# Score blocks built from differences of keys, with row maxima added once per couple of heads

### Which function is being tuned?

```python
def _attention(x, ctx, wq, wk, wv, wo, wob):
    def split_heads(t):
        b, n, _ = t.shape
        return t.reshape(b, n, HEADS, D_HEAD).transpose(0, 2, 1, 3)
    q = split_heads(x @ wq)
    k = split_heads(ctx @ wk)
    v = split_heads(ctx @ wv)
    sim = jnp.einsum('bhid,bhjd->bhij', q, k) * SCALE
    attn = jax.nn.softmax(sim, axis=-1)
    out = jnp.einsum('bhij,bhjd->bhid', attn, v)
    b, h, n, d = out.shape
    out = out.transpose(0, 2, 1, 3).reshape(b, n, h * d)
    return out @ wo + wob
```

### What was edited?

Block 0 of a couple is built as before. Block s > 0 is no longer begun anew: the matmuls add (K of block s - K of block s-1) times Q to what the banks hold from block s-1. So the row maxima, added in block 0, stay in all four. The 384 differences of keys (K_step) are made at the eviction of the keys: ScalarE copies columns 0 to 383 out of PSUM, VectorE subtracts them from columns 128 to 511, ScalarE rounds the result to the high part KD, and GpSimd writes the low part into KLO. VectorE's own write of KLO shrinks to 128 columns. The idle matmuls read the rounded tile of ones that exists anyway (`ones_r`, fp32r) in place of a bf16 tile of zeros. To make room, xhat holds one batch in place of two (the second batch's rows of the first layer are normalised later, and each normalisation waits for the transpose of the one before), and two small mask tiles lie in K_step's room.

```diff
-        xhat = sb("xhat", [128, NT, C])
+        xhat = sb("xhat", [128, TB, C])
...
+        KD = sb("KD", [128, 2, T - 128], f32r)
+        K_step = sb("K_step", [128, 2, T - 128])
...
-            pool.memset(steady[:, :], 0.0).then_inc(steady_zeroed, 1)
+            pool.memset(ones_r[:, :].bitcast(f32), 1.0).then_inc(ones_written, 1)
...
+            def key_steps_lo(c):
+
+                pool.wait_ge(kd_hi, c + 1)
+                pool.tensor_tensor(QK[:, c % RING, KLO, 128:T], K_step[:, c % 2, :], KD[:, c % 2, :].bitcast(f32),
+                                   ALU.subtract).then_inc(kd_lo, 1)
...
                     key_sum(c, 1)
+                    if c + 1 < COUPLES:
+                        key_steps_lo(c + 1)
...
             def normalise_rows(nth_ln, b):
                 act.wait_ge(ln_rstd, nth_ln)
+                if nth_ln > 1:
+                    act.wait_ge(ln_turned, nth_ln - 1)
...
             def k_out(c):
                 act.wait_ge(k_ready, c + 1)
+                if c >= 2:
+                    act.wait_ge(kd_lo, c - 1)
+                act.activation(K_step[:, c % 2, :], ps[:, X_BANK, 0:T - 128], ACT.Copy)
                 act.activation(QK[:, c % RING, KHI, :], ps[:, X_BANK, :], ACT.Copy).then_inc(k_hi, 1)
+
+            def key_steps_hi(c):
+                act.wait_ge(k_cut, c + 1)
+                act.activation(KD[:, c % 2, :], K_step[:, c % 2, :], ACT.Copy).then_inc(kd_hi, 1)
...
                     exps(c, 1)
+                    if c + 1 < COUPLES:
+                        key_steps_hi(c + 1)
...
             def k_rest(c):
                 dve.wait_ge(k_hi, c + 1)
-                dve.tensor_tensor(QK[:, c % RING, KLO, :], ps[:, X_BANK, :], QK[:, c % RING, KHI, :].bitcast(f32),
-                                  ALU.subtract).then_inc(k_lo, 1)
+                dve.tensor_tensor(QK[:, c % RING, KLO, 0:128], ps[:, X_BANK, 0:128],
+                                  QK[:, c % RING, KHI, 0:128].bitcast(f32), ALU.subtract)
+                dve.tensor_tensor(K_step[:, c % 2, :], ps[:, X_BANK, 128:T], K_step[:, c % 2, :], ALU.subtract).then_inc(k_cut, 1)
...
-                    pe.matmul(ps[:, bank, :].rearrange("p (n r) -> p n r", n=TB), steady[:, :],
-                              steady[:, :].unsqueeze(1).to_broadcast([128, TB, 128]), start=True, stop=True)
+                    pe.matmul(ps[:, bank, :].rearrange("p (n r) -> p n r", n=TB), ones_r[:, :],
+                              ones_r[:, :].unsqueeze(1).to_broadcast([128, TB, 128]), start=True, stop=True)
...
             def scores(c, s):
...
+                if s == 1:
+                    pe.wait_ge(kd_lo, c + 1)
                 q = QK[:, c % RING, :, :]
-                keys = slice(s * 128, (s + 1) * 128)
-                for n, (k_part, q_part) in enumerate(((KHI, QHI), (KHI, QLO), (KLO, QHI))):
+                low = q[:, KLO, s * 128:(s + 1) * 128]
+                high = q[:, KHI, 0:128] if s == 0 else KD[:, c % 2, (s - 1) * 128:s * 128]
+                for n, (k_part, q_part) in enumerate(((high, QHI), (high, QLO), (low, QHI))):
                     for e in range(2):
                         own = slice(D * e, D * e + D)
-                        pe.matmul(ps[:, S0 + e, :], q[own, k_part, keys], q[own, q_part, :], start=n == 0, stop=False)
-                for e in range(2):
-                    own = slice(D * e, D * e + D)
-                    mm = pe.matmul(ps[:, S0 + e, :], ones_r[own, :], QM[own, c % 2, :], start=False, stop=True)
+                        mm = pe.matmul(ps[:, S0 + e, :], k_part[own, :], q[own, q_part, :], start=n + s == 0,
+                                       stop=n == 2 and s > 0, skip_group_check=True)
+                if s == 0:
+                    for e in range(2):
+                        own = slice(D * e, D * e + D)
+                        mm = pe.matmul(ps[:, S0 + e, :], ones_r[own, :], QM[own, c % 2, :], start=False, stop=True,
+                                       skip_group_check=True)
                 mm.then_inc(s_ready, 1)
```

More of the change, by code:

```diff
@@ L110, in decoder_stack_kernel @@
         tri_bf = sb("tri_bf", [128, 128], bf16)
-        ones_row = sb("ones_row", [1, 128])
-        steady = sb("steady", [128, 128], bf16)
         ctxT = sb("ctxT", [CE, B * S])
@@ L135, in decoder_stack_kernel @@
         QHI, QLO, KHI, KLO = range(4)
+        KD = sb("KD", [128, 2, T - 128], f32r)
+        K_step = sb("K_step", [128, 2, T - 128])
+        flat_K_step = K_step.rearrange("p r k -> p (r k)")
         QM = sb("QM", [128, 2, T], f32r)
         ones_r = sb("ones_r", [128, 128], f32r)
+        ones_row = ones_r[0:1, :].bitcast(f32)
         ones_c = sb("ones_c", [128, D])
@@ L193, in decoder_stack_kernel @@
         rden0 = sb("rden0", [128, TB * G0])
-        tm8 = sb("tm8", [1, B, T], u8)
-        tmr = sb("tmr", [1, B, T], bf16)
+        tmr = flat_K_step[0:1, 0:T].bitcast(bf16).rearrange("p (b t) -> p b t", b=B)
+        tm8 = flat_K_step[0:1, T:T + T // 2].bitcast(u8).rearrange("p (b t) -> p b t", b=B)
         onehot = sb("onehot", [1, 128], bf16)
@@ L209, in decoder_stack_kernel @@
         setup_done, zeroed_b = sem("setup_done"), sem("zeroed_b")
-        steady_zeroed = sem("steady_zeroed")
+        ones_written = sem("ones_written")
         dve_step, pool_step, pad_written = sem("dve_step"), sem("pool_step"), sem("pad_written")
@@ L228, in decoder_stack_kernel @@
         w_hi, w_lo = sem("w_hi"), sem("w_lo")
-        k_ready, k_hi, k_lo = sem("k_ready"), sem("k_hi"), sem("k_lo")
+        k_ready, k_hi, k_cut = sem("k_ready"), sem("k_hi"), sem("k_cut")
+        kd_hi, kd_lo = sem("kd_hi"), sem("kd_lo")
         q_ready, q_hi, q_lo = sem("q_ready"), sem("q_hi"), sem("q_lo")
@@ L595, in _ @@
             pool.memset(Vpad[:, TB:NT, :, :], 0.0).then_inc(zeroed_v, 1)
-            pool.memset(ones_row[:, :], 1.0).then_inc(setup_done, 1)
             pool.memset(ones_c[:, :], 1.0).then_inc(setup_done, 1)
-            pool.memset(ones_r[:, :].bitcast(f32), 1.0).then_inc(setup_done, 1)
             pool.memset(mcol[:, :, :], 0.0).then_inc(setup_done, 1)
@@ L617, in _ @@
             fill0.rest()
+            key_steps_lo(0)
             ahead = Filler(tail(-1), zero_blocks(0))
@@ L650, in normalise_rows @@
                 act.wait_ge(ln_rstd, nth_ln)
+                if nth_ln > 1:
+                    act.wait_ge(ln_turned, nth_ln - 1)
                 for n in range(b * TB, (b + 1) * TB):
-                    ins = act.activation(xhat[:, n, :], x[:, n, :], ACT.Identity, bias=shift[:, n:n + 1],
+                    ins = act.activation(xhat[:, n % TB, :], x[:, n, :], ACT.Identity, bias=shift[:, n:n + 1],
                                          scale=rstd[:, n:n + 1])
@@ L905, in sums_out @@
                 act.activation(Osb, ps[:, O_BANK, :], ACT.Copy).then_inc(o_copied, 1)
-            for b in range(B):
-                normalise_rows(b + 1, b)
+            normalise_rows(1, 0)
             act.wait_ge(consts_loaded, 32)
@@ L915, in _ @@
                 q_out0(u)
+                if u == 0:
+                    normalise_rows(2, 1)
             fill = Filler(early())
@@ L937, in _ @@
             q_out(0)
+            key_steps_hi(0)
             k_out(1)
@@ L1344, in _ @@
             ahead = Filler(tail(-1))
-            dve.wait_ge(setup_done, 6)
+            dve.wait_ge(setup_done, 4)
             dve.wait_ge(sel_done, 2)
@@ L1393, in _, with idle_ones @@
         def _(pe):
-            def zeros(bank, count):
+            def idle_ones(bank, count):
                 for _ in range(count):
-                    pe.matmul(ps[:, bank, :].rearrange("p (n r) -> p n r", n=TB), steady[:, :],
-                              steady[:, :].unsqueeze(1).to_broadcast([128, TB, 128]), start=True, stop=True)
+                    pe.matmul(ps[:, bank, :].rearrange("p (n r) -> p n r", n=TB), ones_r[:, :],
+                              ones_r[:, :].unsqueeze(1).to_broadcast([128, TB, 128]), start=True, stop=True)
             def turn_rows(nth_ln, b, bank):
@@ L1402, in turn_rows @@
                 for t in range(TB):
-                    mm = pe.transpose(ps[:, bank, t * 128:(t + 1) * 128], xhat[:, b * TB + t, :], ident)
+                    mm = pe.transpose(ps[:, bank, t * 128:(t + 1) * 128], xhat[:, t, :], ident)
                 mm.then_inc(ln_turned, 1)
@@ L1573, in first_tail @@
                 yield 15
-                zeros(F1, 10)
+                idle_ones(F1, 10)
                 turn_rows(ln_nth(h, FF), b, F1)
@@ L1592, in first_tail @@
                 yield 19
-                zeros(F1, 20)
+                idle_ones(F1, 20)
                 turn_rows(ln_nth(h, ATTN), b, F1)
@@ L1773, in last_tail @@
                 h, l, b = LAST, layer_of(LAST), batch_of(LAST)
-                zeros(S0, 22)
+                idle_ones(S0, 22)
                 turn_rows(ln_nth(h, CROSS), b, F1)
@@ L1877, in q_proj @@
             def q_proj(c):
-                pe.wait_ge(k_lo, c + 1)
```

(19 more changed lines are left out.)

### What does the profiler show before the change?

One profiled execution on the slowest core, in us unless ns is written; L12 is line 12 of the kernel. 1 busy time (PEld: TensorE's weight loads), 2 busy tenths in 40 slices (PEclk: granted clock), 3 DMA queues, 4 the chain that ended last, 5 costly groups with the idle time before them and its releaser, 6 DMA issues.

```text
span 1090.0 us, 16394 instructions
## 1 busy us (share of the span) xinstructions
PE 1029.0 (94%) x6308; PEld 588.8 (54%) x6308; DVE 671.2 (62%) x1402; ACT 550.1 (50%) x782; POOL 566.3 (52%) x476
## 2 busy tenths in 40 slices
PE   8899988899999999999999999999999999999978
PEld 3554554445565555555546655454554566555535
DVE  3865651667555675666765667666676655856452
ACT  3465545345564556544565545654356554554323
POOL 5323333256564756566565647567474656563521
PEclk9999999899999999999999999999999999999999
DMA  3230101000012000011001200000000000000000
GB/s 88 69 112 25 54 1 39 2 1 1 19 50 69 1 1 2 1 39 40 1 1 37 69 1 2 1 1 2 1 1 2 29 1 1 1 1 10 1 1 10
DMA packets 14077, 21.34 MB, mean 20 GB/s; under 512 B 1840, under 2 KB 11664, under 8 KB 13328
## 3 DMA queue, kind: packets, MB, share of 16 engines
q1 hardware_dynamic: 12848, 19.77, 6.1%
q10 hardware_dynamic: 1056, 0.52, 0.2%
q0 software_dynamic: 96, 0.00, 0.0%
HBM read 17.67 MB, written 0.52 MB: 17 GB/s over the span
## 4 chain that ended last, share of the span: by engine, by line
PE 74%; DVE 11%; ACT 7%; issue 4%; POOL 4%; DMA 0%; SPq 0%; POOLq 0%; DVEq 0%; ACTq 0%
PE ps L1941 14%; PE ps L1927 12%; PE ps L1892 3%; PE ps L1601 3%; PE ps L1906 3%; PE ps L1930 3%; PE ps L1863 2%; PE ps L1958 2%; PE ps L1677 2%; ACT xhat L652 2%; PE ps L1738 2%; PE ps L1701 2%; PE ps L1658 2%; PE ps L1469 2%; PE ps L1705 2%
## 5 line engine op out<-in xcount | busy, mean ns | idle before, releaser
L1271 DVE TENSOR_REDUCE mcol<-ps 128x2 f32<-128x1024 f32 x192 | 233.9, 1218 | 148.5 <-PE ps L1906 147.5
L899 ACT ACTIVATE room<-ps 128x1024 f32<-128x1024 f32 x192 | 196.6, 1024 | 189.2 <-PE ps L1930 188.9
L579 POOL TENSOR_TENSOR Psum<-Psum,room 128x1024 f32<-128x1024 f32 x94 | 222.8, 2370 | 18.9 <-ACT room L899 9.6
L1941 PE MATMUL ps<-room,V 128*64 128x512 f32 x768 | 196.3, 611 | 0.0
L1927 PE MATMUL ps<-QK 64*128 64x512 f32 x1152 | 185.8, 427 | 2.2 <-ACT room L899 2.2
L587 POOL TENSOR_TENSOR room<-O_l,spread 128x512 f32<-128x512 f32 x47 | 60.1, 1278 | 237.6 <-issue 178.3
L1927 PEld LDWEIGHTS ps<-QK 64*128 64x128 f32 x1152 | 93.8, 185 | 80.2 <-issue 57.6
L575 POOL TENSOR_TENSOR Psum<-room 128x1024 f32<-128x1024 f32 x48 | 113.8, 2371 | 21.3 <-ACT room L899 21.3
L1941 PEld LDWEIGHTS ps<-room,V 128*64 128x64 f32 x768 | 42.3, 135 | 76.2 <-issue 75.1
L1906 PE MATMUL ps<-QK 64*128 64x512 f32 x384 | 78.1, 400 | 4.7 <-DVE QM L1275 4.1
L1288 DVE RECIPROCAL Lc<-O_l 32x8 f32<-32x8 f32 x384 | 74.8, 195 | 12.1
(11 more groups left out here) (239 smaller groups left out, 1711.5 us busy)
## 6 DMA issues: line engine op xcount, KB each, us to landing
wraw<-in_w_attn SPq DMA_DIRECT2D x3, 1024.0 KB, 6.1
wx<-in_w_cross SPq DMA_DIRECT2D x3, 1024.0 KB, 7.4
room<-in_w_attn SPq DMA_DIRECT2D x3, 1024.0 KB, 5.9
wc<-in_w_ctx SPq DMA_DIRECT2D x3, 768.0 KB, 5.3
wf<-in_w_ff SPq DMA_DIRECT2D x3, 768.0 KB, 5.8
QK<-hTl SPq DMA_DIRECT2D x32, 64.0 KB, 2.0
wqk<-in_w_qk SPq DMA_DIRECT2D x8, 129.0 KB, 2.2
wf<-in_w SPq DMA_DIRECT2D x1, 768.0 KB, 7.4
```

Of the source, the lines that this page charges most:

```text
L579: ins = pool.tensor_tensor(Psum[:, :, :], Psum[:, :, :], Pt[:, c % 2, s, :, :], ALU.add)
L899: act.activation(Pt[:, c % 2, s, :, :], ps[:, S0:S0 + 2, :], ACT.Exp, scale=SCALE).then_inc(s_exp, 1)
L1271: dve.tensor_reduce(mcol[:, :, t], ps[:, M0:M0 + 2, :], X, ALU.max, negate=True).then_inc(d_max, 1)
L1941: mm = pe.matmul(ps[own, O_BANK, :], V[:, c % 2, s, own], Pt[:, c % 2, s, e, :], start=s == 0, stop=s == TB - 1)
```

### What were the times without the change?

| what | value |
| --- | --- |
| median of 3 runs | 1094.5 us (1090.08 to 1094.68) |
| profiled execution | 1091.77 us, span 1090.0 us |
| mean granted TensorE clock | 0.989 of full speed |
| TensorE matmuls busy | 1029.0 us (94%), 6308 instructions |
| VectorE busy | 671.2 us (62%) |
| ScalarE busy | 550.1 us (50%) |
| GpSimd busy | 566.3 us (52%) |
| chain that ended last | TensorE 74%, VectorE 11%, ScalarE 7%, issue 4%, GpSimd 4% |

### What happened to the run time?

The edit hardly moved the run time (-0.47%).

The kernel after takes 1087.25 us (median, 1083.94 to 1089.48) against 1091.56 us (1088.83 to 1097.15) for the kernel before, 20 executions of each: ratio 0.9953, 95% interval 0.9941 to 0.9966. That is 0.5% or about 5 us faster, where 20 us were forecast. The profiled execution has a span of 1086.9 us, 3.1 us under that of before.

What follows compares the result with a forecast made beforehand. TensorE was taken to bound the loop over the couples; 32 us gained, less 9 for waits and 3 for added work, gave 20 us, so 1074 us, 8 times in 10 between 1062 and 1085.

Steps and rivals of the forecast that it cites:

- TensorE bounds the loop: Loop over the 48 couples of heads: TensorE is the limit, busy 94% of the span and engine of most waits.
- A pair costs 0.22 us, 144 pairs 32 us: Score blocks 1 to 3: each removed pair of added-maxima matmuls saves 0.22 us start to start, at most 32 us.
- 20 couples, those that wait for Q's low part, lose the pairs of block 2 and block 3, 9 us: Couples without filler work ahead of the values: 0.44 us each turns into wait, 9 us off the gain.
- The added work hides but for 3 us: ScalarE copies, GpSimd subtraction and VectorE's split key eviction: hidden in idle time except some late evictions, 3 us.
- Slower, 1106 us, if ScalarE's copies stood wholly ahead of the exponentials: ScalarE in the loop: 43 us of copies delaying exponentials TensorE waits for would give 1106 us; slower had chance 0.04.

### Why was the prediction wrong?

**The main cause.** The change removes 144 pairs of matmuls, 0.23 us each, about 33 us of TensorE's time, and the kernel is 0.5% (5 us) faster. A third of it, 11 us, lies in the last score block (block 3) of each couple of heads, and there TensorE hadn't been the limit. Behind that block stands the row maximum of a later couple (L1906 before, L1930 after). It overwrites the PSUM bank from which VectorE builds QM, the row maxima laid out for TensorE, so it waits for QM. In the kernel before it loads its weights 0.11 us after QM is done, and its matmuls start only 0.09 us later than they do when QM holds them; in the kernel after QM holds them, and the removed pair turned into wait in 45 of 47 couples. With QM's product cut to half (0.42 us instead of 0.69) the kernel after fell from a ratio of 0.9953 to 0.988 of before, and the traces show 11.1 us of it in just this place. The second cause is the work added on the other engines: the same matmuls taken out of the kernel before with nothing added gave a ratio of 0.986, so the added work costs 0.0093, 10 us; 6 us of these came back when GpSimd's subtraction was cut from 384 to 8 columns, and about 4 us at the same granted clock. Another 4 us, by the traces, come from the keys' longer way over ScalarE and VectorE.

**Point by point.**

- "TensorE bounds the loop", by 94% busy and most of the chain: too coarse. The Trainium skill, Perfetto Trace Analysis, Identifying the Most-Contended Engine, says that matmul busy time is no good measure of how close TensorE is to its limit, since matmuls are pipelined. This trace agrees: with 288 matmuls fewer TensorE is still busy 93% of the span, and the 0.14 us by which the row maximum is held shows no idle time, because the record of the matmul ahead covers it.
- "A pair costs 0.22 us, 144 pairs 32 us": right (0.23 us where nothing else waits; 11.5 us in the last block with half of QM).
- "20 couples, those that wait for Q's low part, lose the pairs of block 2 and block 3, 9 us": the step that failed first. For block 2 the reasoning held: with nothing added 3.4 us were lost, the pairs of 14 couples and not 20. The 4.6 us lost in the kernel after are near the estimate's 4.4 by luck, since 1.2 us of them come from the added work. For block 3 the prediction took the couples of another wait. The list of waits gave the row maximum's wait for QM as 4.1 us in 6 places, and the prediction took it to hold in the same 20 couples; it held in 45 couples, and 10.6 us were lost. A wait list counts idle time, and a releaser that comes just in time leaves none.
- "The added work hides but for 3 us": the term was mis-sized, 10 us. The durations were near (489 and 520 ns for 450 foreseen, 1004 for 960), and ScalarE and GpSimd were idle for about half of the span, as said. But each engine does its work in order, and in certain couples what stands behind the new operation was awaited: the sum of exponentials in couple 30, for which TensorE waited 0.43 us before and 1.36 us after. In the fourth couple of each half a transpose stood behind the keys' subtraction on VectorE, and that cost 0.45 us each time, 2.7 us in all.
- "Slower, 1106 us, if ScalarE's copies stood wholly ahead of the exponentials": didn't happen; the added work of all engines together cost 10 us, and GpSimd's part and that of the keys' way were about equal.

So 33.6 us, less 10.6 (block 3), 4.6 (block 2), 10.5 (block 1), 2.6 (block 0) and the 0.2 of the last couple's block 3, which no distance holds, gives 5.1 us in the loop. Another 2 us went outside of it. Of these 1.2 came ahead of the loop, where the granted clock of the profiled executions, from 190 us to the loop's first score block, was 0.81 after and 0.88 before; the kernel with the matmuls taken out and nothing added shows the same (0.82, a start 1.7 us later), so they aren't the added work's. The rest is open. Of the 10.5 us of block 1, 3.1 lie in two couples in which the granted clock fell to half for 3.4 us in the profiled execution.

### What carries over to other kernels?

Before pricing work taken off the limiting engine, measure at each place the slack of what follows: the time from the last releaser's end to the start of the waiting instruction, less the least seen for such a hand-over. Here the matmuls of the row maximum started 0.23 us after QM in most couples and 0.14 us where they were held, so 0.09 us at most could be gained, though the list of waits shows next to nothing; removing more work ahead of it gives nothing until the releaser is shortened too. The weight load ahead of them is only a first sign: it came 0.11 or 0.12 us after QM both where the matmuls were held and where, with half of QM, they weren't. Work moved to an engine that is idle half of the time has to be placed by what stands behind it in that engine's order.

### What did the runs show of the hardware?

From a pair of 64-row matmuls to the next such pair 0.23 us pass from start to start, to a 128-row matmul 0.33 us, and from a pair that stands between 128-row ones 0.43 us. Moving one pair of each couple to between weighted sums made the kernel before 1.0% slower (0.34 us per couple). In this kernel the order by shape was worth more than the short wait.

A wait of 0.14 us in front of a matmul also lengthened what followed: the row maximum took 0.50 us (0.41 before), and the next matmul started 0.44 us behind it (0.35 before), so that even the 0.09 us that the matmul gained at its own start, measured from the end of QM, were lost.

The granted clock fell for 3.4 us in two couples (6 and 38) of the kernel after, each time right behind 32 matmuls of 64 columns. The same matmuls stand there in the kernel before, and its clock didn't fall. Windows of couple 6, after and then before (stretch and length in us; busy us and number of instructions of PE, PEld, DVE, ACT and POOL; granted clock, DMA share, GB/s):

```profile
316.00:319.40 3.40, 3.40 (x12) 1.05 (x10) 1.23 (x1) 2.51 (x4) 1.56 (x1) 0.51 0.00 0
```

```profile
315.50:318.90 3.40, 3.40 (x26) 1.44 (x27) 1.47 (x2) 2.21 (x3) 1.16 (x1) 1.00 0.03 5
```

At 0.51 of full speed (the level of 1.2 GHz) 12 matmuls fall into the window instead of 26, and the block took 1.5 us longer than in the kernel with the small subtraction. The kernel with half of QM showed such a fall in couple 22 alone, those with nothing added and with the small subtraction in none of these three places; the latter showed one in couple 1 (1.2 us longer). So of the 6 us between the kernel after and the one with the small subtraction about 2 go with the clock of the executions compared. Whether the change makes such falls more frequent or they are chance stays open.
